# Two loops written out, key parts stored six times, and the mask's later parts moved into the position products

**Profile.** One profiled execution on the slowest core, in us unless ns is written; L12 is line 12 of the kernel. 1 busy time (PEld: TensorE's weight loads), 2 busy tenths in 40 slices (PEclk: granted clock), 3 DMA queues, 4 the chain that ended last, 5 costly groups with the idle time before them and its releaser, 6 DMA issues. The chain is left out here.

```text
span 1027.3 us, 32778 instructions
## 1 busy us (share of the span) xinstructions
PE 829.4 (81%) x12147; PEld 675.9 (66%) x12147; DVE 667.0 (65%) x1981; ACT 440.3 (43%) x735; POOL 350.3 (34%) x471
## 2 busy tenths in 40 slices
PE   4677699898989989719889989887888777687891
PEld 2445587786868778616567567566588676677781
DVE  6984477675767667655686899989475754324423
ACT  3463254353535445513435446535353544234440
POOL 4554000000000000012121144554245688756671
PEclk9898799998999989858998899899798899789996
DMA  8466654353544435149999980000222245347664
GB/s 233 125 192 170 163 143 131 108 142 101 144 125 117 137 101 142 55 150 130 143 147 189 142 101 17 19 17 16 71 75 79 85 130 141 108 130 222 173 176 126
DMA packets 125889, 126.27 MB, mean 123 GB/s; under 512 B 15885, under 2 KB 99986, under 8 KB 125616
## 3 DMA queue, kind: packets, MB, share of 16 engines
q1 hardware_dynamic: 121200, 115.80, 50.0%
q0 software_dynamic: 4544, 8.44, 2.4%
HBM read 75.27 MB, written 49.81 MB: 122 GB/s over the span
## 5 line engine op out<-in xcount | busy, mean ns | idle before, releaser
L797 ACT ACTIVATE probs<-psum 128x1024 f32<-128x1024 f32 x64 | 129.2, 2018 | 92.1 <-PE psum L886 92.1
L1372 ACT ACTIVATE hE<-psum,w 128x128 f32<-128x128 f32 x312 | 89.2, 369 | 156.2 <-PE psum L1855 156.2
L861 PE MATMUL psum<-q_stack,window 128*128 128x16 bf16 x4096 | 132.1, 192 | 0.0
L861 PEld LDWEIGHTS psum<-q_stack,window 128*128 128x128 bf16 x4096 | 126.4, 100 | 0.0
L1839 PE MATMUL psum<-sums,hE 128*128 128x128 f32 x624 | 95.3, 300 | 26.5 <-DVE xe L1657 22.6
L1263 POOL DMA_INDIRECT y_rows<-y,y_at x78 | 80.3, 1030 | 90.2 <-DVE y L1647 74.2
L851 PEld LDWEIGHTS psum<-q_content,k_stack 128*128 128x128 bf16 x2048 | 82.5, 101 | 37.5 <-DMA k_stack<-k_scratch 8.6
L1839 PEld LDWEIGHTS psum<-sums,hE 128*128 128x128 f32 x624 | 83.8, 208 | 33.4 <-ACT hE L1372 16.2
L778 POOL COPY v_now<-V_all 128x128 f32 (+1 forms) x64 | 18.9, 296 | 245.0 <-PE psum L877 245.0
L1855 PE MATMUL psum<-xe,w 128*128 128x128 f32 x624 | 92.9, 297 | 10.0 <-POOL w L1273 5.7
L851 PE MATMUL psum<-q_content,k_stack 128*128 128x32 bf16 x2048 | 86.5, 198 | 9.9 <-DMA k_stack<-k_scratch 8.1
(11 more groups left out here) (246 smaller groups left out, 1608.4 us busy)
## 6 DMA issues: line engine op xcount, KB each, us to landing
sums<-w2e SPq DMA_DIRECT2D x78, 256.0 KB
x_rows<-RT SPq DMA_DIRECT2D x2, 8256.0 KB, 72.9
os_scratch<-o_sum SPq DMA_DIRECT2D x64, 128.0 KB, 3.1
q_scratch<-q_part SPq DMA_DIRECT2D x48, 128.0 KB, 2.3
k_scratch<-k_part SPq DMA_DIRECT2D x24, 256.0 KB, 2.9
q_stack<-q_scratch SPq DMA_DIRECT2D x64, 96.0 KB
q_content<-q_scratch SPq DMA_DIRECT2D x64, 96.0 KB
k_stack<-k_scratch SPq DMA_DIRECT2D x64, 96.0 KB
```

The source lines that it names most:

```text
L797: act.activation(probs[(k + 1) % 2][:, :].rearrange("p (n i) -> p i n", n=BLK), S_ps[(k + 1) % 3].rearrange("p a (i n) -> p (a i) n", n=BL ...
L861: mm = pe.matmul(sv[:, i // 32, i % 32, :], wnd[:, SEQ - 1 - i:SEQ - 1 - i + KEYS], qi[:, i, :], start=False, stop=False, skip_group_check ...
L1372: ins = act.activation(hE[j % 2][:, c, :], hidden(b, j)[:, c * P:(c + 1) * P], ACT.Relu, bias=b1[:, c:c + 1])
```

**Timings so far.**

| what | before |
|---|---|
| time, median of 3 runs (lowest, highest) | 1023.73 us (1021.66, 1026.86) |
| the profiled execution: its time, its span | 1029.08 us, 1027.3 us |
| TensorE matmul busy | 829.4 us (81%) |
| VectorE busy | 667.0 us (65%) |
| ScalarE busy | 440.3 us (43%) |
| GpSimd busy | 350.3 us (34%) |
| mean granted TensorE clock | 0.895 |
| DMA moved | 126.27 MB |
| position products, first and last start | 97.4 us, 426.9 us |

**Task.**

```python
content = einsum('nqhs,nrhs->nhqr', query + content_bias, key_content)
positions = rel_shift(einsum('nqhs,rhs->nhqr', query + position_bias, key_position))
scores = (content + positions) / sqrt(8) + token_mask * -1e9      # 16 heads, 64 queries, 128 keys
attn = softmax(scores, axis=3)
out = einsum('nhqr,nrhs->nqhs', attn, value)
```

**Modification.** Both loops are written out, so that each engine runs straight-line code. Query and key parts are both stored six times in scratch, in fewer and larger transfers, and a unit's keys are loaded in one transfer. The two mask products of a unit are gone: the second and third part of the mask lie in rows 51 and 52 of the position products' stationary operand, which are ones in the moving one. As these rows differ with the query token, the windows of a head are copied out, into a tile `wide` of 128 x 64 x 128 bf16, one of two: head 0 by VectorE at the end of part one, the others by GpSimd in three chunks of 22, 21 and 21 tokens in successive steps, and then two transfers write the two mask rows.

```diff
-Q_PARTS = (0, 0, 0, 1, 1, 2)
-K_PARTS = (0, 1, 2, 0, 1, 0)
+Q_PARTS = (0, 1, 2, 0, 1, 0)
+K_PARTS = (0, 0, 0, 1, 1, 2)
+CHUNKS = ((0, 22), (22, 43), (43, SEQ))
...
+        def windows(kp_stack, h, a, b):
+            one = kp_stack[:, h, a:a + KEYS]
+            return bass.AP(tensor=one.tensor, offset=one.offset, ap=[one.ap[0], [1, b - a], [1, KEYS]])
...
+        def set_mask(sp, b):
+            for part in range(2):
+                sp.dma_start(wide[b][MASK_ROW + part:MASK_ROW + part + 1, :, :],
+                             mask_parts[SEQ * part:SEQ * part + SEQ, :]).then_inc(mask_set[b], 16)
...
         def over_groups(eng, body, count=None):
-            for g in range(2):
-                body(g, g % 2, g // 2)
-            with eng.Fori(1, GROUPS // 2 - 1) as i:
...
+            for g in range(GROUPS):
                 body(g, g % 2, g // 2)
...
+                dve.wait_ge(kp_stacked, 16 * 19)
+                dve.tensor_copy(wide[0][:, :, :], windows(kp_stack, 0, 0, SEQ)).then_inc(window_ready, 1)
...
         def run_steps(eng, step, rounds=ROUNDS, count=None, per=0):
-            for k in range(-3, 1):
+            for k in range(-3, UNITS):
                 step(0, k)
-            with eng.Fori(0, rounds) as it:
...
                 def step(it, k):                      # GpSimd
-                    if is_unit(it, k + 3) and (k + 3) % NBLK == 0:
-                        wait_units(pool, scored, it, k + 2)
-                        carry(pool)
-                        pool.tensor_copy(window[(k + 3) // NBLK % 3][:, :], kp_stack[:, head_of(it, k + 3), :])\
-                            .then_inc(window_ready, 1)
                     if is_unit(it, k + 1):
                         wait_units(pool, values_done, it, k)
                         carry(pool)
                         pool.tensor_copy(v_now[(k + 1) % 2][:, :, 0:S0],
...
+                    for n, (first, end) in enumerate(CHUNKS):
+                        u = k + 7 - n
+                        if is_unit(it, u) and u % NBLK == 0:
+                            if n == 0:
+                                wait_units(pool, scored, it, u - NBLK)
+                                carry(pool)
+                            pool.tensor_copy(wide[u // NBLK % 2][:, first:end, :],
+                                             windows(kp_stack, head_of(it, u), first, end)).then_inc(window_ready, 1)
...
                     if part == 0:
                         wait_units(pe, exp_done, it, k - 2)
-                        for a in range(2):
-                            pe.matmul(S_ps[b][:, a, :], mask_parts[:, :], tokens2[:, 512 * a:512 * a + 512],
-                                      start=True, stop=False, skip_group_check=True)
-                        wait_units(pe, unit_loaded[b], it, k + 1, 16 * UNIT_LOADS, 3)
+                        wait_units(pe, unit_loaded[b], it, k + 1, 64, 3)
...
-                        mm = pe.matmul(sv[:, i // 32, i % 32, :], wnd[:, SEQ - 1 - i:SEQ - 1 - i + KEYS], qi[:, i, :],
+                        mm = pe.matmul(sv[:, i // 32, i % 32, :], wnd[:, SEQ - 1 - i, :], qi[:, i, :],
```

More of the change, by code:

```diff
@@ L45 @@
 PARTS = 3
-Q_PARTS = (0, 0, 0, 1, 1, 2)
-K_PARTS = (0, 1, 2, 0, 1, 0)
-K_RUNS = (3, 2, 1)
-Q_STORED, K_STORED = 16 * len(Q_PARTS), 16 * PARTS
+Q_PARTS = (0, 1, 2, 0, 1, 0)
+K_PARTS = (0, 0, 0, 1, 1, 2)
+STORED = 48
 WIN = SEQ - 1 + KEYS + 1
+MASK_ROW = 48 + PARTS
+CHUNKS = ((0, 22), (22, 43), (43, SEQ))
 REV = KEYS + 1
@@ L112, in constants @@
     put("ident", np.eye(P))
-    put("same_token", p % SEQ == np.arange(SEQ)[None, :])
+    put("same_token", SEQ - 1 - p % SEQ == np.arange(SEQ)[None, :])
     put("same_seq_tok", p // SEQ == np.arange(8 * HC)[None, :] % 8 // 4)
     put("head_rows", p // S0 == np.arange(H0)[None, :])
-    put("bias_on", (p % 64 >= 48) & (p % 64 < 48 + PARTS))
+    put("bias_on", ((p % 64 >= 48) & (p % 64 < 48 + PARTS)) | ((p >= MASK_ROW) & (p < MASK_ROW + 2)))
     put("minus_upper", -1.0 * (p >= 64))
@@ L238, in tiles @@
             return ap.rearrange("p (t c) -> p t c", t=GT)
+        window_ready = sem("window_ready")
+        mask_set = [sem(f"mask_set{b}") for b in range(2)]
+        def windows(kp_stack, h, a, b):
+            one = kp_stack[:, h, a:a + KEYS]
+            return bass.AP(tensor=one.tensor, offset=one.offset, ap=[one.ap[0], [1, b - a], [1, KEYS]])
         heads_ctx = ExitStack()
@@ L251, in flamingo_kernel @@
         ones_rows = sb("ones_rows", [32 * PARTS, P], BF16, att_ctx)
-        mask_sb = sb("mask_sb", [P, KEYS], stack=att_ctx)
-        neg_mask = sb("neg_mask", [P, KEYS], stack=att_ctx)
         mask_first = sb("mask_first", [P, KEYS], BF16, att_ctx)
-        mask_rest = sb("mask_rest", [P, KEYS], stack=att_ctx)
         mask_second = sb("mask_second", [P, KEYS], BF16, att_ctx)
         mask_parts = sb("mask_parts", [P, KEYS], BF16, att_ctx)
-        tokens2 = sb("tokens2", [P, UTOK], BF16, att_ctx)
+        wide = [sb("wide0", [P, SEQ, KEYS], BF16, att_ctx)]
         q_part = [sb(f"q_part{b}", [P, PARTS, GTOK], BF16, att_ctx) for b in range(2)]
@@ L262, in flamingo_kernel @@
         WT0 = sb("WT0", [P, WEIGHT0_W], stack=proj_ctx)
+        mask_sb = sb("mask_sb", [P, KEYS], stack=proj_ctx)
+        neg_mask = sb("neg_mask", [P, KEYS], stack=proj_ctx)
+        mask_rest = sb("mask_rest", [P, KEYS], stack=proj_ctx)
         c_now = sb("c_now", [P, GT, D], stack=proj_ctx)
@@ L282, in flamingo_kernel @@
         mask_loaded = sem("mask_loaded")
-        mask_ready = sem("mask_ready")
         stack_set = sem("stack_set")
+        set_up = sem("set_up")
         dve_setup = sem("dve_setup")
@@ L294, in flamingo_kernel @@
         xn_p = sem("xn_p")
-        kp_stored = sem("kp_stored")
         kp_stacked = sem("kp_stacked")
@@ L316, in flamingo_kernel @@
         k_stored = [sem(f"k_stored{b}") for b in range(2)]
-        gates_ready = sem("gates_ready")
         def passed_since(eng, sem, value):
@@ L347, in flamingo_kernel @@
         UNITS = H0 * NBLK
-        ROUND = 3 * NBLK
+        ROUND = 6 * NBLK
         ROUNDS = UNITS // ROUND
         unit_loaded = [sem(f"unit_loaded{b}") for b in range(3)]
-        qv = q_scratch.rearrange("h c s g t -> h (c s) (g t)")
-        kv = k_scratch.rearrange("h c s g t -> h (c s) (g t)")
-        UNIT_LOADS = 3 + len(K_RUNS)
+        qv = q_scratch.rearrange("h s c g t -> h (s c) (g t)")
+        kv = k_scratch.rearrange("h s c g t -> h (s c) (g t)")
         def head_of(it, k):
             return (ROUND // NBLK) * it + k // NBLK
+        def set_mask(sp, b):
+            for part in range(2):
+                sp.dma_start(wide[b][MASK_ROW + part:MASK_ROW + part + 1, :, :],
+                             mask_parts[SEQ * part:SEQ * part + SEQ, :]).then_inc(mask_set[b], 16)
         def load_unit(sp, it, k):
@@ L366, in load_unit, with store @@
               .then_inc(unit_loaded[b], 16)
[L367 to L371, removed]
+            sp.dma_start(k_stack[b][0:48, :], kv[h, :, blk * 2 * UTOK:(blk + 1) * 2 * UTOK])\
+              .then_inc(unit_loaded[b], 16)
+        def store(sp, scratch, part, parts, g, done):
+            at = 0
+            while at < len(parts):
+                n = at + 1
+                step = parts[n] - parts[at] if n < len(parts) and parts[n] - parts[at] in (0, 1) else None
+                while n < len(parts) and parts[n] - parts[n - 1] == step:
+                    n += 1
+                src = part[:, parts[at]:parts[at] + n - at, :] if step else \
+                    part[:, parts[at]:parts[at] + 1, :].broadcast_to([P, n - at, part.shape[2]])
+                sp.dma_start(scratch[:, :, at:n, g, :].rearrange("h s c t -> (h s) c t"), src).then_inc(done, 16)
+                at = n
         def store_q(sp, g, b):
-            for n, part in enumerate(Q_PARTS):
-                sp.dma_start(q_scratch[:, n, :, g, :], q_part[b][:, part, :]).then_inc(q_stored[b], 16)
+            store(sp, q_scratch, q_part[b], Q_PARTS, g, q_stored[b])
         def store_k(sp, g, b):
-            for part in range(PARTS):
-                sp.dma_start(k_scratch[:, part, :, g, :], k_part[b][:, part, :]).then_inc(k_stored[b], 16)
+            store(sp, k_scratch, k_part[b], K_PARTS, g, k_stored[b])
         T_x, T_c, Q_ps = psum[:, 0, :], psum[:, 1, :], psum[:, 2, :]
@@ L401, in _ @@
                 sp.wait_ge(dve_setup, 5)
-                sp.dma_start(kp_scratch.rearrange("a p r -> p a r"), kp_part[:, :, :]).then_inc(kp_stored, 16)
-                sp.wait_ge(kp_stored, 16)
+                sp.dma_start(kp_scratch.rearrange("a p r -> p a r"), kp_part[:, :, :]).then_inc(kp_stacked, 16)
+                sp.wait_ge(kp_stacked, 16)
                 sp.wait_ge(half_set, 3)
@@ L408, in _ @@
                     for row, part in enumerate(K_PARTS):
-                        sp.dma_start(kp_stack[half + row * S0:half + (row + 1) * S0, :, at:at + w],
+                        sp.dma_start(kp_stack[half + row:half + 48:len(K_PARTS), :, at:at + w],
```

(49 more changed lines are left out.)

**After the run.** The edit cost 0.74% of the run time.

The changed kernel took 1029.81 us (median of 20 runs, 1022.13 to 1041.98) against 1022.63 us before (20 runs, 1016.02 to 1031.71): 1.0074 times the time before, 95% interval 1.0044 to 1.0103. By the ratio it is slower by 0.7%, some 7.6 us, where 18 us were forecast. A ratio leaves out the executions that took over 1.5% longer than the fastest of their kernel; the medians do not.

What follows compares the result with a forecast made beforehand. The prediction took TensorE as the attention's limit, with VectorE close behind. From 1024 us it took 50 us of savings and added 65 us for held casts and 3 us for a copy: 1042 us, range 975 to 1070.

Steps and rivals of the forecast that it cites:

- the jumps of the loop: Attention loop: each jump idles TensorE 4.2 us and slows its next products; some five at 4.5 us, 22 us saved.
- the mask products: Attention, TensorE: two products per unit take 0.60 us, about 0.43 us of pace; times 64 units, 28 us saved.
- VectorE's casts held behind GpSimd's copies: Attention: casts in the chain of maxima wait for one or two chunks; 3 to 5.7 us per head, 15 heads, 65 us lost.
- the copy at the end of part one: End of part one: VectorE's own copy of head 0 adds about 3 us.
- the rest of the change: Stores and transfers: doubled key stores and fewer, larger transfers were said to roughly cancel.
- left VectorE a spare: Attention: VectorE's chain about 4.1 us against TensorE's 4.7 us step; spare under 0.2 us once that step is 4.25 us.
- The clock: Attention: some clock lost in the waits for held casts, counted within the 65 us without its own size.

**Why the prediction was wrong.**

The prediction set 50 us of savings (22 for the jumps of the loop, 28 for the mask products) against 68 us of cost (65 for VectorE's casts held behind GpSimd's copies, 3 for the copy at the end of part one) and said 1042 us, 18 us slower. Measured were 1029.8 against 1022.6 us, 7.6 us slower. The main cause was the one forecast, and it is shown: with GpSimd's copies cut to one token a chunk the changed kernel took 996.7 us, so the copies cost 33 us and turn a faster kernel into a slower one. The direction was right and the sizes were off. In place of 50 us of savings and 68 us of cost the kernels show 38 us of savings (loops and mask products out together), 33 us for the copies, about nothing for the copy at the end of part one, and 13 us for the rest of the change, which the prediction had cancel: 1022.6 - 38 + 33 + 13 is about 1030 us. These differences carry 7 to 11 us of uncertainty each.

- **The casts held by GpSimd's copies: 65 us was the term that was mis-sized; it measured 33 us.** The mechanism is the one forecast, which was read from a single cast in part one that took 5.52 us and ended with GpSimd's memsets: in the changed kernel a 32x32 cast of 0.17 us takes up to 2.33 us and ends within 0.1 us of the end of GpSimd's chunk. VectorE loses about 3.1 us in each head, TensorE's values wait mostly 1.2 to 1.9 us for it, and a head's four steps take 20.6 us. Against the 16.4 us of four undisturbed steps without mask products (4.1 us each) that is 4.2 us a head, inside the 3 to 5.7 us forecast, and 59 us for the 14 heads that it hit. The mistake was to hold it against this ideal: with the copies cut down many steps take 4.2 to 4.8 us, so fewer than 4.2 us a head come back.
- **The mask products: 28 us forecast, 26 us when taken away alone, but only about 5 us once the jumps are gone as well** (the two together save 38 us, the jumps alone 33 us; the 5 us are not clear of zero). With the copies there they are worth little: a head took about 21 us with copies and mask products and 20.6 us with copies alone, because the held step of 5.95 us is VectorE's. The savings were summed as if they were independent. The prediction read TensorE's step as 4.7 us and left VectorE a spare; undisturbed it was 4.50 us, and 4.07 to 4.10 us without the mask products, as long as the 4.1 us estimated for VectorE's chain. That this missing spare is why stalls then cost more is a reading, which no run separates.
- **The jumps: 22 us forecast, 33 us measured** with the loops alone written out. Not five but four showed, 5.6 to 6.3 us each with the clock after them, 24 us, and the stalls of 0.3 to 0.9 us inside the rounds went with them.
- **VectorE's copy of the first head at the end of part one, 3 us:** it took 2.74 us, and TensorE's first position product started at 97.4 us as before, so it cost about nothing. It did stretch GpSimd's last subtraction from 2.1 to 3.46 us.
- **The rest of the change, which the prediction had cancel:** the changed kernel with its copies cut down took 996.7 us and the kernel before with loops and mask products out 983.0 us, 13 to 14 us apart. This term was put at nothing without a row to show it.
- **The clock** was forecast as a part of the loss without a size. It fell from 0.95 to 0.83 of full speed in the attention: the held step kept the full clock, the two after it had 0.50 to 0.76 in nearly every head and took 5.2 to 5.3 us where 4.1 us would do, and of that about 1.5 us a head is the clock (estimate). It went back to 0.94 when the copies were cut. With the loops out and nothing else changed it was 0.99, and 0.91 with the copies added.

One account by heads: before, a head took 18.0 us and all jumps and stalls 33 us; after, it takes 20.6 us and there are no jumps. 14 heads times 2.6 us is 36 us, less 33 us is 3 us. Measured were 7.6 us in the whole, and 1.5 us less than before in the attention of the two profiled executions: a gain and a loss of like size nearly cancel, so the difference itself comes out only roughly.

The Trainium skill ("GPSIMD Engine Reference", section "Key points") says that GpSimd shares its SBUF interfaces with VectorE, with contention for instructions in a two-port mode or with two SBUF inputs. The traces agree as far as they show it: held were casts with one SBUF input, in what mode they do not tell, and, once, a subtraction with two (2.34 us instead of 0.18), while the reductions that read PSUM kept 1239 and 279 ns. The Trainium skill ("Runtime: NRT & Kernel Launch", section "Instruction fetch mechanics") says that a branch breaks the sequential prefetch, and names this as one reason why kernels prefer full unrolling; the four waits of 3.4 to 4.2 us, gone when the loops are written out, agree, though no run shows what they are made of.

Left open: between the changed kernel with its copies cut down and the kernel before with loops and mask products out, 13 to 14 us apart, lie the mask transfers into the wide tile (two late in the attention, 1.6 us together), the small copies and the key layout stored six times. The two intervals overlap (0.9671 to 0.9824 and 0.9556 to 0.9695 of the kernel before), and the difference wasn't taken apart. Open too is why straight-line code with steps of 4.1 us has stalls of 0.2 to 0.8 us.

**What to carry to other kernels.**

When a product on the busiest engine is replaced by copies on an idle one, ask what the copies share with the engine that is second in line: here GpSimd had the time, but its copies of 2.4 us held VectorE's 0.17 us casts to their end, and VectorE had almost no spare. Do not add two savings on one engine unseen: work out its step with both, and compare it with the chain of the next engine. And writing out the loops alone, the plainest part of this change, gives 992.6 us, which is better than the whole.

**What the runs showed of the hardware.**

- The hold goes both ways. In the changed kernel GpSimd's values copy beside the end of VectorE's 1.22 us product took 0.42 us instead of 0.29, and GpSimd's 2.13 us subtraction took 3.46 us beside VectorE's copy of 8192 elements.
- A tiny instruction can pay as much as a large one: a cast of 32 elements a partition was held 2.15 us, to the end of the copy in progress. One copy is no bound on the price, either: in part one of the kernel before a cast of 128x128 took 5.52 us, across the rest of a GpSimd subtraction and two memsets that followed it back to back.
- A jump of the loop cost TensorE 3.4 to 4.2 us of standing and about 1.3 to 2.6 us more, with products at the lower of its two levels afterwards (values 1.08 us instead of 0.65).
- In the changed kernel one wait of mostly 1.2 to 1.9 us in a head of 20.6 us was followed by a granted clock of 0.59 to 0.69 in the next step, in 13 of 14 heads. With the copies added to the kernel before, a wait of 1.39 us was followed by the full clock in three heads and by 0.50 to 0.75 in six.
- The clock was nearly always at its full level, 0.99 in the mean of 120 to 390 us, in the kernel with the loops out, where TensorE's stalls were few. With the mask products gone too it was 0.95, with stalls of 0.2 to 0.8 us and no longer wait. Why it falls there is open.
